# A chunked delta-rule layer: three of four groups of chunk inversions computed inside the recurrence, and four more masks on ScalarE

### What does this kernel compute?

```python
q = _l2_normalize(q); k = _l2_normalize(k)
alpha = jax.nn.sigmoid(x @ Wa + ba)
beta = jax.nn.sigmoid(x @ Wb + bb)
def step(state, inp):
    q_t, k_t, v_t, a_t, b_t = inp
    pred = jnp.einsum('bhde,bhd->bhe', state, k_t)
    error = v_t - pred
    update = jnp.einsum('bhe,bhd->bhde', b_t[..., None] * error, k_t)
    state = a_t[..., None, None] * state + update
    out = jnp.einsum('bhde,bhd->bhe', state, q_t)
    return (state, out)
_, ys = lax.scan(step, state0, (qt, kt, vt, at, bt))
```

### Which lines change?

`solve_chunks` is gone and `recur` does its work. Group 0 is inverted at the head of `recur`; groups 1 to 3 are inverted in 14 parts, one in each iteration of VectorE, 5 iterations or more ahead of their first load. The elimination works on two halves of the heads in turn. The records go out in two pieces, the loads lead by 5 tiles where it was 7, and `y_sb` and the record buffer are single. Of the 4 masks of each operand of `kabd`, VectorE keeps 1 (it was 3) and ScalarE takes 3 (it was 1). The loops of `recur` are written out on all engines but TensorE.

```diff
+class Unrolled(Skew):
+    def run(self, iteration, first, peel, end):
+        for k in range(first, end):
             iteration(Step(0, k, self.unroll))
...
-def solve_chunks(nc, bias, c, d):
...
-def recur(nc, c, d):
+def recur(nc, bias, c, d):
...
-        y_sb = sb("y_sb", [P, 2, HPQ, B, QUAD])
+        y_sb = sb("y_sb", [P, HPQ, B, QUAD])
...
-        KAV = 3
-        FIRST, PEEL, END = -7, 4, TILES
+        KAV = 1
+        FIRST, PEEL, END = -5, 4, TILES
+        PARTS, LEAD = 14, 5
...
         def _(sp):
-            sk = Skew(sp, TILES, 4)
+            sk = Unrolled(sp, TILES, 4)
             sp.wait_ge(s["clear_end"], 1)
             sp.wait_ge(s["clear_y"], 1)
...
+            def load_group(g):
+                if g > 0:
+                    sp.wait_ge(s["kk_free"], g)
+                rows = slice(g * P, (g + 1) * P)
+                sp.dma_start(kk_qk[:].rearrange("p a t h i -> p (a t h i)"),
+                             d["gram"].rearrange("c (b r) f -> (c b) (r f)", b=B)[rows]).then_inc(s["kk_in"], 16)
+                sp.dma_start(ab[:].rearrange("p t h -> p (t h)"),
+                             d["ab"].rearrange("(c t) n -> c (t n)", t=C)[rows]).then_inc(s["kk_in"], 16)
...
             def load(t):
+                if t.j % GROUP == 0:
+                    sp.wait_ge(s["att_out"], 16 * (t.j // GROUP + 1))
+                    sp.wait_ge(s["inv_out"], 16 * (t.j // GROUP + 1))
...
             def iteration(t):
-                sk.do(load, t.plus(7))
+                sk.do(load, t.plus(LEAD))
+                if t.j + LEAD < TILES and (t.j + LEAD) % GROUP == 0:
+                    load_end((t.j + LEAD) // GROUP)
                 sk.do(store, t.plus(-1))
                 sk.do(spread_y, t.plus(2))
+                if t.j % GROUP == 2 and t.j // GROUP + 2 < GROUPS:
+                    load_group(t.j // GROUP + 2)
+
+            load_group(0)
+            load_group(1)
...
             def copy_y(t):
                 act.wait_ge(s["y"], t.j + 1)
-                at_least(act, s[f"ybd{t.p}"], t.half * 16 * NQ)
+                u = t.plus(-1)
+                at_least(act, s[f"ybd{u.p}"], (u.half + 1) * 16 * NQ)
...
+                g, part = (t.j + LEAD) // GROUP + 1, (t.j + LEAD) % GROUP
+                if g < GROUPS and part == 0:
+                    gate_values(g)
+                if g < GROUPS and part == 6:
+                    store_att(g)
+                if g < GROUPS and part == PARTS:
+                    store_inv(g)
...
+            def eliminate(g, first, end):
+                for i in range(first, end):
+                    nt, n = C - 1 - i, H // 2
+                    part = prod[:, :, 0:n * i * nt].rearrange("p u (j h t) -> p u j h t", j=i, h=n)
+                    for u in range(2):
+                        hs = slice(u * n, (u + 1) * n)
+                        dve.wait_ge(s["inverse"], half_done[u])
+                        half_done[u] = step(dve.tensor_tensor(
+                            part[:, u], inv[:, i, hs, i + 1:C].unsqueeze(1).broadcast_to([P, i, n, nt]),
+                            inv[:, 0:i, hs, i].unsqueeze(3).broadcast_to([P, i, n, nt]), ALU.mult))
...
+            ROW = (0, 6, 10, 13, C + 1)
+            COL = (1, 4, 6, 7, 8, 9, 10, 12, C - 1)
+            def invert(g, part):
+                if part == 0:
+                    begin(g)
+                elif part < 5:
+                    decays(g, ROW[part - 1], ROW[part])
+                    if part == 4:
+                        factors(g)
+                elif part == 5:
+                    lower(g)
+                else:
+                    eliminate(g, COL[part - 6], COL[part - 5])
+            for part in range(PARTS):
+                invert(0, part)
             def iteration(t):
+                g, part = (t.j + LEAD) // GROUP + 1, (t.j + LEAD) % GROUP
                 sk.do(spread_ka, t.plus(3))
+                if g < GROUPS and part < PARTS:
+                    invert(g, part)
                 sk.do(lambda u: next_state(u, 0), t)
                 sk.do(lambda u: next_state(u, 1), t)
                 sk.do(carry, t.plus(1))
...
         def _(pool):
+            pool.memset(record[:], 0.0).then_inc(s["blank"], 1)
             pool.memset(ybd[:], 0.0).then_inc(s["clear_y"], 1)
```

More of the change, by code:

```diff
@@ L108, in run @@
         for k in range(stop, end):
+            iteration(Step(0, k, self.unroll))
+class Unrolled(Skew):
+    def run(self, iteration, first, peel, end):
+        for k in range(first, end):
             iteration(Step(0, k, self.unroll))
@@ L1036, in _ @@
             sk.run(lambda t: sk.do(spread1, t.plus(-2)), -1, 6, TILES + 3)
-def solve_chunks(nc, bias, c, d):
[L1041 to L1161, removed]
-        @block.gpsimd
-        def _(pool):
-            pool.memset(record[:], 0.0).then_inc(s["blank"], 1)
@@ L1192, in recur @@
         tmp = sb("tmp", [P, B, HPQ, HD])
-        end_decay = sb("end_decay", [P, TILES, B * HPQ])
+        end_decay = sb("end_decay", [P, 2, GROUP, B * HPQ])
+        kk_qk = sb("kk_qk", [P, 2, C, H, C])
+        ab = sb("ab", [P, C, 2 * H])
+        ab_bias = sb("bias", [P, 2 * H])
+        gates = sb("gates", [P, C, 2 * H])
+        neg_b = sb("neg_b", [P, C, H])
+        decay = sb("decay", [P, 3, H, C])
+        record = sb("record", [P, C, REC])
+        area = max(i * (C - 1 - i) for i in range(C))
+        prod = sb("prod", [P, 2, (H // 2) * area])
+        chunk_end = sb("chunk_end", [P, H])
+        kk, qk = kk_qk[:, 0], kk_qk[:, 1]
+        inv = record[:, :, 0:H * C].rearrange("p j (h t) -> p j h t", h=H)
+        att = record[:, :, INV_COLS:INV_COLS + H * C].rearrange("p i (h t) -> p i h t", h=H)
+        from_k, from_start, to_end, of_v = (record[:, :, H * C + n * H:H * C + (n + 1) * H] for n in range(4))
+        of_q = record[:, :, REC - H:REC]
+        alpha, beta = gates[:, :, 0:H], gates[:, :, H:2 * H]
         ps_wwt = pb("ps_wwt", [P, ROWS, 2, HPQ * HR])
@@ L1198, in recur @@
         ps_s4 = ps_s[:].rearrange("p b (q n e) -> p b q n e", q=NQ, n=2)
-        names = ["in0", "in1", "in2", "in3", "clear", "clear_end", "clear_y", "end", "tmp", "kv", "kd", "gq", "tbd", "begun", "chunk_begun", "spread_begun", "kab_v",
+        names = ["in0", "in1", "in2", "in3", "clear", "clear_end", "clear_y", "tmp", "kv", "kd", "gq", "tbd", "begun", "chunk_begun", "spread_begun", "kab_v",
                  "kab_s", "w", "wsb", "wt", "wu", "y", "ysb", "ybd0", "ybd1", "seq0", "seq1", "ss0", "ss1",
-                 "st0", "st1", "s0", "s1", "o0", "o1", "out0", "out1"]
+                 "st0", "st1", "s0", "s1", "o0", "o1", "out0", "out1",
+                 "end0", "end1", "bias", "blank", "kk_in", "kk_free", "biased", "gates", "inverse", "att_ready", "inv_ready",
+                 "att_out", "inv_out", "end_out"]
         s = {n: ctx.semaphore("c_" + n) for n in names}
@@ L1211, in _, with load_end @@
         def _(sp):
-            sk = Skew(sp, TILES, 4)
+            sk = Unrolled(sp, TILES, 4)
             sp.wait_ge(s["clear_end"], 1)
             sp.wait_ge(s["clear_y"], 1)
-            for q in range(NQ):
-                sp.dma_start(end_decay[q * QUAD:q * QUAD + HD],
-                             d["end"][q].partition_broadcast(HD)).then_inc(s["end"], 16)
+            sp.dma_start(ab_bias[:], bias.partition_broadcast(P)).then_inc(s["bias"], 16)
+            def load_group(g):
[6 more added lines that the diff above has]
+                             d["ab"].rearrange("(c t) n -> c (t n)", t=C)[rows]).then_inc(s["kk_in"], 16)
+            def load_end(g):
+                sp.wait_ge(s["end_out"], 16 * (g + 1))
+                if g >= 2:
+                    sp.wait_ge(s["tmp"], GROUP * (g - 1))
+                for q in range(NQ):
+                    sp.dma_start(end_decay[q * QUAD:q * QUAD + HD, g % 2],
+                                 d["end"][q, g * GROUP:(g + 1) * GROUP].partition_broadcast(HD)).then_inc(s[f"end{g % 2}"], 16)
             def load(t):
+                if t.j % GROUP == 0:
+                    sp.wait_ge(s["att_out"], 16 * (t.j // GROUP + 1))
+                    sp.wait_ge(s["inv_out"], 16 * (t.j // GROUP + 1))
                 at_least(sp, s["kv"], t.j - 3)
@@ L1236, in spread_y @@
                     rows = slice(q * QUAD, (q + 1) * QUAD)
-                    sp.dma_start(ybd[rows, t.p, q], y_sb[rows, t.p]).then_inc(s[f"ybd{t.p}"], 16)
+                    sp.dma_start(ybd[rows, t.p, q], y_sb[rows]).then_inc(s[f"ybd{t.p}"], 16)
             def store(t):
@@ L1335, in _ @@
         def _(act):
-            sk = Skew(act, TILES, 4)
+            sk = Unrolled(act, TILES, 4)
             act.wait_ge(s["clear"], 2)
@@ L1365, in copy_y @@
                 act.wait_ge(s["y"], t.j + 1)
-                at_least(act, s[f"ybd{t.p}"], t.half * 16 * NQ)
+                u = t.plus(-1)
+                at_least(act, s[f"ybd{u.p}"], (u.half + 1) * 16 * NQ)
                 for r in range(ROWS):
```

(100 more changed lines are left out.)

### What did one profiled run look like?

How to read it: one execution, slowest core, us unless ns; L and a number is a source line. 1 busy time by engine, 2 the same in 40 slices (tenths; PEclk the granted TensorE clock), 3 DMA queues, 4 the chain that set the end, 5 groups by cost and what they waited for, 6 DMA issues and landing times. The chain is left out here.

```text
span 1906.5 us, 60399 instructions
## 1 busy us (share of the span) xinstructions
PE 1209.0 (63%) x20196; PEld 1004.5 (53%) x20197; DVE 1300.5 (68%) x3084; ACT 908.6 (48%) x2228; POOL 565.1 (30%) x728
## 2 busy tenths in 40 slices
PE   0068885078888887100007999999997991488870
PEld 0057774067777776000005677777775881377760
DVE  1646665379999998499946677777772565566663
ACT  0357764056666665000004566666664453477760
POOL 0722223423333333400014333333330125322216
PEclk9999998599999999555557999999998995699995
DMA  7911112534444444435236677777765997411115
GB/s 254 272 57 50 52 52 76 155 120 164 157 157 165 159 163 158 201 153 232 108 129 189 176 197 201 196 202 197 205 181 124 291 317 241 124 51 50 50 48 176
DMA packets 194012, 297.85 MB, mean 156 GB/s; under 512 B 39122, under 2 KB 141138, under 8 KB 192338
## 3 DMA queue, kind: packets, MB, share of 16 engines
q1 hardware_dynamic: 180498, 256.54, 43.9%
q10 hardware_dynamic: 7296, 23.63, 3.1%
q0 software_dynamic: 6144, 16.79, 3.0%
HBM read 147.40 MB, written 122.19 MB: 141 GB/s over the span
## 5 line engine op out<-in xcount | busy, mean ns | idle before, releaser
L1032 POOL TENSOR_TENSOR a_kbd<-a_kqt,const_mask_sb 128x1024 f32<-128x1024 f32 x64 | 125.8, 1965 | 283.8 <-ACT a_kqt L936 283.8
L1275 PE MATMUL c_ps_wwt<-c_tbd,c_kv 64*32 64x64 f32 x4096 | 56.6, 228 | 236.3 <-DVE c_tbd L1416 231.9
L1275 PEld LDWEIGHTS c_ps_wwt<-c_tbd,c_kv 64*32 64x32 f32 x4096 | 45.8, 107 | 250.5 <-issue 250.5
L1009 DVE TENSOR_TENSOR a_kbd<-a_kqt,const_mask_sb 128x1024 f32<-128x1024 f32 x64 | 147.4, 2304 | 9.6 <-ACT a_kqt L936 9.6
L1313 PE MATMUL c_ps_s<-c_ybd,c_state 128*16 128x128 f32 x4096 | 127.9, 277 | 16.7 <-issue 14.3
L642 DVE TENSOR_TENSOR fe_h_hl<-fe_psh,fe_h_hl 128x512 fp32r<-128x512 f32 x160 | 110.3, 692 | 30.9 <-ACT fe_h_hl L584 27.6
L1313 PEld LDWEIGHTS c_ps_s<-c_ybd,c_state 128*16 128x16 f32 x4096 | 108.6, 98 | 32.8 <-issue 31.3
L1439 DVE TENSOR_TENSOR c_state<-c_ps_st,c_tmp 128x256 f32<-128x256 f32 x128 | 53.2, 424 | 101.5 <-PE c_ps_st L1320 100.6
L1465 POOL TENSOR_TENSOR c_kv<-c_qkv_in,c_rec_in 128x256 f32<-128x256 f32 x128 | 78.4, 633 | 146.8 <-PE c_ps_wwt L1275 134.9
L1301 PE MATMUL c_ps_y<-c_kabd,c_wu 64*32 64x128 f32 x4096 | 118.3, 287 | 1.3 <-issue 1.3
L485 PE MATMUL fe_psx<-const_ident_sb,fe_xs 128*128 128x128 f32 x160 | 32.4, 286 | 136.7 <-DMA fe_xs<-slot_rows 136.7
(11 more groups left out here) (176 smaller groups left out, 3698.0 us busy)
## 6 DMA issues: line engine op xcount, KB each, us to landing
c_ybd<-c_y_sb SPq DMA_DIRECT2D x256, 128.0 KB, 2.3
c_qkv_in<-projections SPq DMA_DIRECT2D x64, 384.0 KB, 3.1
records<-b_record ACTq DMA_DIRECT2D x4, 4736.0 KB, 19.2
c_rec_in<-records SPq DMA_DIRECT2D x64, 296.0 KB, 3.3
projections<-a_proj SPq DMA_DIRECT2D x64, 256.0 KB, 2.7
projections<-a_tok SPq DMA_DIRECT2D x64, 256.0 KB, 2.1
chunk_products<-a_gram SPq DMA_DIRECT2D x64, 256.0 KB, 2.2
b_kk_qk<-chunk_products SPq DMA_DIRECT2D x4, 4096.0 KB, 18.5
```

Of the source, the lines that this page charges most:

```text
L1009: dve.tensor_tensor(kbd[:, t.p, 0].rearrange("p h (b t) -> p h b t", b=B), kqt[:, t.p, 0:B, 0].unsqueeze(1).broadcast_to([P, HALF, B, C]), ...
L1032: pool.tensor_tensor(kbd[:, t.p, 1].rearrange("p h (b t) -> p h b t", b=B), kqt[:, t.p, B:2 * B, 0].unsqueeze(1).broadcast_to([P, HALF, B, ...
L1275: last = pe.matmul(ps_w[q * QUAD:(q + 1) * QUAD, r, m], kv[rows, t.p, h], tbd[rows, t.p, :, h], start=True, stop=True)
```

### How fast was the old version?

| | before |
|---|---|
| time, median of 3 runs (lowest to highest) | 1900.75 us (1898.43 to 1901.57) |
| profiled execution, its own time | 1908.21 us |
| profiled execution, span | 1906.5 us |
| busy in the span: PE / DVE / ACT / POOL | 1209.0 / 1300.5 / 908.6 / 565.1 us |
| mean granted TensorE clock | 0.872 of full |
| DMA, mean over the span | 156 GB/s |

### What did the forecast say?

The prediction took VectorE alone to bound the inversion and TensorE the recurrence (busy 96.30 of 100 us). 1900.75 us less 139 gained plus 40 given back made about 1802 us, range 1782 to 1832.

### Faster or slower?

The kernel now needs 2.8% less time.

| | before | after |
|---|---|---|
| time, median of 4 runs (lowest to highest) | 1901.16 us (1898.43 to 1904.03) | 1849.24 us (1838.64 to 1853.17) |
| ratio to before, 95% interval | | 0.9718 (0.9673 to 0.9763) |
| profiled execution, span | 1906.5 us | 1836.9 us |
| first matmul of the recurrence | 1004.03 us | 862.81 us |
| 60 tiles of the recurrence | 413.5 us | 487.5 us |

The kernel is 52 us faster (the median before is now that of four runs, one more than ahead). In the profiled executions the recurrence starts 141.2 us earlier, and its first 60 tiles then take 74.0 us longer (from the first transposes of the state of tile 0 to those of tile 60). The profiled execution after is the fastest of its four runs, and the one before (1908.21 us) lies above all its four; their spans differ by 69.6 us, where the medians differ by 51.9.

The account below looks back on a forecast made before the run.

Parts of the forecast that it names:

- What was gained: Serial path before the recurrence: three groups removed, 129 us, plus 18 us smaller items, less 8 us later start; 139 us gained.
- The transfers: In the recurrence: about 9 MB of group loads and stores, y's spreading queued behind a 4 MB load; 15 us given back.
- VectorE's parts: In the recurrence: VectorE needs about 7.1 us in a tile of 6.7, evened by slack; 5 us a group, 15 in all.
- ScalarE and the masks: In the recurrence: four more masks bring ScalarE to some 6 us a tile; 5 us given back.
- Filling and instruction fetches: In the recurrence: filling with parts in it, and instruction fetches; 5 us given back.
- The way to the other side: Recurrence: VectorE's late state and queued transfers stall TensorE over 2 us at nearly every tile; 147 us back, about 1909; slower 0.02.

### Why was the prediction wrong?

The direction held, and so did the kinds of cost that were named; the time (1802 us, range 1782 to 1832) was too low by 47 us, and the measured 1849.24 us lies outside the range. The step that failed is one term of the sum: the bulk transfers in the recurrence, put at 15 us, cost 55.1 us by the medians and 50.7 us in the recurrence's first 60 tiles.

**What was gained.** The prediction took 129 us for three groups out of the serial path and 10 us more net of the later start, 139 us. The first matmul of the recurrence moved from 1004.03 to 862.81 us, by 141.2 us. This term held.

**The transfers, the step that failed.** The prediction said that about 9 MB of loads and stores a group would go through a DMA at a share of 0.73, that the spread of y (four small transfers a tile, which TensorE's next advance of the state needs) would queue behind a 4 MB load, and counted 15 us. With the bulk transfers of groups 1 to 3 in the recurrence left out the kernel took 1794.18 us in place of 1849.24. That these transfers now run in the recurrence and delay the spread there, in nine tiles that lose 58 us together, is the main cause of the distance from the forecast. The 15 us named only a load as what delays the spread. But each store stalled a tile as well: tiles 10, 26 and 42 took 13.0, 12.6 and 12.3 us and tiles 18 and 34 13.8 and 14.5, where 6.5 was the pace before; behind the two loads lay tile 20, at 16.1, and tile 4, at 13.5. The Trainium skill states (DMA: Bandwidth & Descriptors, "Queues, rings and completion order" and "Issuing engines are not separate DMA queues") that all issuing engines use the same 16 DMA engines, each of which goes round its queues a packet at a time. The trace agrees with that sharing: from 1036 to 1056 us the store's queue held 41.4% of the engines' time and the queue with the spread 46.5%. The spread, which landed in 2.3 us before, came 12.3 us after its issue began; how much of that is the sharing was not measured.

Most of the cost is the burst, the length of one bulk transfer beside the small ones. With the same bytes cut into pieces of 336 to 1024 KB, spread over the iterations, the kernel took 1809.69 us, 39.6 us less (28.0 in the 60 tiles), at a higher DMA share (0.80 against 0.76). A second buffer for y changed the time by 4.6 us, within the scatter.

A second thing that the sum lacked is TensorE's clock. In the 60 tiles TensorE was busy for 414.9 us with the bulk transfers and 398.6 without, at mean granted clocks of 0.93 and 0.99: some 16 of their 50.7 us are slower matmuls and not waiting.

**VectorE's parts.** For the inversion of three groups in 14 parts each, one in a tile, the prediction counted 15 us, by 7.1 us of work in a tile of 6.7, evened out by slack. With the parts of groups 1 to 3 left out the kernel took 1823.45 us: they cost 25.8 us by the medians and 14.7 us in the 60 tiles. So whether this term was too small is open. The mechanism held in the main: the tiles with heavy parts and their neighbours grew, as tile 15 from 7.1 to 10.6 us, and most others kept their pace. The sum also lacked that VectorE and GpSimd slow each other, told below.

**ScalarE and the masks.** 5 us were counted for ScalarE's four more masks. That cost was not isolated; in the quiet tiles 44 to 57, which have the masks but no parts, the pace is 6.5 and 7.0 us as before, so that it is nothing that shows there. The move itself is worth it: with the four masks back on VectorE the kernel took 1867.68 us, 18.4 more.

**Filling and instruction fetches.** 5 us were counted. From the first matmul of the recurrence to tile 0's transposes it took 22.5 us before and 23.5 after, so that filling cost 1 us. At the same pace in the quiet tiles the written-out loops cost nothing that shows.

The sum with measured terms: 1901.16 - 141.2 + 55.1 + 25.8 = 1840.9 us. The 8 us up to 1849.24 are not assigned; the two experiments are not independent of each other, and the changed kernel's own runs differ by 15 us. In the 60 tiles it is much the same: of the 74.0 us given back 50.7 go with the transfers, 14.7 with the parts, and 8.6 with neither alone.

**The way to the other side** was late states and queued transfers at nearly every tile. It did not come: nine tiles stall for a transfer and a few more for VectorE.

### What carries over to other kernels?

Work that is moved under a loop brings its transfers along, and a share of free DMA time says nothing of what they cost: ask which small transfer TensorE waits for in each turn, how much slack its landing has, and how many microseconds of bulk may stand beside it, on any queue. Here, before the change, the four transfers of a spread were issued from 1207.17 us on and the advance of the state began at 1212.73; with 2.42 us for the issue and 2.3 to land, that leaves about 1 us of slack, by my estimate. Cut bulk transfers into pieces and spread them. Pieces of 336 and 512 KB brought the tiles with the first store of a group from 13.8 and 14.5 down to 7.3 and 7.2 us and the one behind a load from 16.1 to 10.4 us; a piece of 1024 KB, at 7.1 us to land, still held TensorE for 2.63 us. Smaller ones were not tried. Where TensorE's idle time is booked as "issue", look at what else is released at the same instant.

### What did the runs show of the hardware?

**A stall is paid twice, by the clock.** The windows around tile 18 of the changed kernel, where TensorE's advance of the state waited for a spread from 1046.56 to 1052.45 (PEclk is the granted clock):

```profile
core 0: us, PE busy (x) PEld busy (x) DVE busy (x) ACT busy (x) POOL busy (x), PEclk, DMA share, GB/s
...
1043.00:1049.00 6.00, 3.56 (x84) 2.25 (x81) 5.91 (x16) 3.80 (x10) 0.00 (x0) 0.95 1.06 329
1049.00:1056.00 7.00, 3.55 (x99) 3.10 (x100) 2.19 (x5) 1.68 (x4) 2.03 (x4) 0.55 0.79 210
1056.00:1063.00 7.00, 6.65 (x230) 5.03 (x214) 5.10 (x13) 5.75 (x15) 0.33 (x1) 1.00 0.99 352
```

TensorE stood for 5.89 us, and in the stretch with the rest of that idle time and the matmuls behind it the granted clock was 0.55, nearly all of it at the lower of the two levels (1.2 GHz); the advance of the state took 3.28 us, against 1.94 us at full clock before the change. Over the kernel, TensorE was busy for 18.0 us more with the bulk transfers than without, for the same matmuls (16.3 us of it in the first 60 tiles), so that about a third of what they cost is clock and not waiting. That split compares two profiled executions and was not tried by itself. The smaller transfers did not give this part back: with them TensorE was busy for 414.1 us in the 60 tiles, against 414.9, at a mean clock of 0.95; what they saved is idle time.

**Issuing beside a store gets slower, too.** SyncE took 4.93 to 5.25 us to issue the four transfers of a spread right behind each of the six stores from ScalarE's queue, and 2.42 us in quiet tiles. Behind the two 4 MB loads, on SyncE's own queue, it took 2.44. The cause was not tried.

**VectorE and GpSimd slow each other.** The scaling of keys and values on GpSimd, by lines from 885 to 1390 us (before, changed, and changed with VectorE's parts left out), count, busy time and mean ns:

```profile
L1465 POOL TENSOR_TENSOR c_kv<-c_qkv_in,c_rec_in 128x256 f32<-128x256 f32 x116 | 71.2, 634 | 133.6 <-PE c_ps_wwt L1275 121.7 <-DMA c_rec_in<-records 8.2 <-issue 3.8
```

```profile
L1525 POOL TENSOR_TENSOR c_kv<-c_qkv_in,c_rec_in 128x256 f32<-128x256 f32 x120 | 106.5, 907 | 300.0 <-DMA c_rec_in<-records 300.0
```

```profile
L1538 POOL TENSOR_TENSOR c_kv<-c_qkv_in,c_rec_in 128x256 f32<-128x256 f32 x120 | 72.3, 624 | 333.6 <-DMA c_rec_in<-records 333.6
```

The parts alone take one such instruction from 624 to 907 ns, and beside eliminations a merged pair took 4.21 and 4.99 us (at 1091.78 and 1098.57) where it takes 1.20 alone. In the other direction, an instruction of 16 elements a partition on VectorE (L1445) took 156 to 176 ns in group 0, when GpSimd was still, and 348 ns in the mean and up to 623 ns in the recurrence. Over the whole, the parts kept VectorE busy for 134.0 us in the 60 tiles (336.3 with them, 202.3 without), 44.7 us a group, against 40.5 us for group 0: by my estimate some 4 us a group, or 12 in all, of VectorE's time, of which no run says how much TensorE had to wait for. Both directions fit what the Trainium skill states (SBUF — State Buffer, "SBUF: two separate sides"): VectorE instructions with two inputs in SBUF and GpSimd instructions that read SBUF take a shared port pair in turn, each for its whole length. The parts are made of such instructions nearly throughout; no run here changed their operands to test it.
